# Item 11's cross maxima ahead of item 10's feed forward, behind the last self attention

## What was changed

In slot N the 16 cross maxima of item 11 stand at points 35 to 38, four at each, in place of spread over points 35 to 55. Their splitting follows at point 39, their turning at 40 and their copy at 41, ahead of the feed forward's burst at point 42. In slot N SyncE sends the rows of the maxima ahead of the result of item 10. In slot 13 the first cross values wait for item 10's feed forward to be added (c2_x), as they use the bank from which it is read. All other slots are as before.

```diff
--- before.py
+++ after.py
@@ -320,13 +320,21 @@
             n, a = (s + 1, p - A_FROM) if p >= A_FROM else (s, 64 - A_FROM + p)
             return (n, a) if item(n)[0] else (None, None)
 
+        def cross_at(s, p):
+
+            return [u for u in range(16) if (XA_LAST if s == N else XA_AT)[u] == p]
+
+        def cross_turn(s):
+
+            return XA_LAST[15] + 2 if s == N else XM_TURN
+
         MAX_BANK, MAX_FREED, held = {}, {}, {}
         for s in range(-1, N + 1):
             turn = 0
             for p in range(POINTS):
                 units = [("a_used", 64 * n + a) for n, a in (maxima_at(s, p),) if n is not None]
-                if item(s - 1)[0] and p in XA_AT:
-                    units.append(("xa_used", 16 * (s - 1) + XA_AT.index(p)))
+                if item(s - 1)[0]:
+                    units += [("xa_used", 16 * (s - 1) + u) for u in cross_at(s, p)]
                 for kind, u in units:
                     if item(s - 1)[0] and XA_AT[0] <= p <= XA_AT[-1]:
                         bank = (BANK_A[1], BANK_A[0], BANK_1)[turn % 3]
@@ -588,12 +596,14 @@
                     self_rows_in(s + 1, 0)
                 if s == -1:
                     unroll(3)
+                if s == N:
+                    max_rows_in((QX, QX), mTx, S["xa_mT"], n1, S["xa_rows"])
                 if B * (NL - 2) <= s - 2 < N:
                     b = s - 2 - B * (NL - 2)
                     sp.wait_ge(S["c2_x"], 2 * (s - 1))
                     sp.dma_start(out[b].rearrange("(t p) c -> p t c", p=P), xs[:, T * b:T * b + T, :]).then_inc(
                         S["stored"], 16)
-                if item(n1)[0]:
+                if item(n1)[0] and s < N:
                     max_rows_in((QX, QX), mTx, S["xa_mT"], n1, S["xa_rows"])
                 if item(s + 2)[0]:
                     queries_in(s + 2, 0)
@@ -963,7 +973,7 @@
                         if 2 * n + half:
                             act.wait_ge(half_rows(1 - half), 32 * (n + half))
                         rows_out(mT, turn_bank(n, half), S["a_mTps"], 2 * n + half, S["a_mT"], 24)
-                if l1 and p == XM_TURN + 1:
+                if l1 and p == cross_turn(s) + 1:
                     rows_out(mTx, BANK_1, S["xa_mTps"], n1, S["xa_mT"])
                 if item(s)[0] and p == 3:
 
@@ -1190,6 +1200,8 @@
                 pe.wait_ge(S["xb_exp"], 16 * n + 4 * quad + 4)
                 if quad == 0:
                     pe.wait_ge(S["xb_kv"], 2 * n + 2)
+                    if n == N - 1:
+                        pe.wait_ge(S["c2_x"], 2 * n)
                     pe.wait_ge(S["v_in"], 2 * min(n + 3, N))
                 if quad == 2:
                     pe.wait_ge(S["xb_u"], 2 * n + 1)
@@ -1498,9 +1510,9 @@
                         pe.wait_ge(S["c1_h"], n1 + 1 + 2 * B)
                         mm(PS[:, BANK_1, :], w(f"cq{l1}"), H1[:, :]).then_inc(S["x_qps"], 1)
                 if l1:
-                    if p in XA_AT:
-                        cross_maxima(n1, XA_AT.index(p))
-                    if p == XM_TURN:
+                    for u in cross_at(s, p):
+                        cross_maxima(n1, u)
+                    if p == cross_turn(s):
                         parts_turned(m3x, BANK_1, S["xa_m"], n1, S["xa_mTps"])
                 if l2:
                     quad, k = divmod(p, 5)
@@ -1934,15 +1946,14 @@
                     if p == 17:
                         normed_out(b1, "c1", n1 + 2 * B, XN1, mv, rstd)
                 if l1:
-                    if p in XA_AT:
-                        u = XA_AT.index(p)
+                    for u in cross_at(s, p):
                         t, quarter = u // 4, u % 4
                         dve.wait_ge(S["xa_ready"], 16 * n1 + u + 1)
                         v.tensor_reduce(mnegx[:, t, 4 * quarter:4 * quarter + 4],
                                         PS[:, MAX_BANK["xa_used", 16 * n1 + u], 0:4 * NC].rearrange(
                                             "p (j n) -> p j n", n=NC), AX.X,
                                         ALU.max, negate=True).then_inc(S["xa_used"], 1)
-                    if p == XA_AT[15] + 1:
+                    if p == (XA_LAST if s == N else XA_AT)[15] + 1:
                         dve.wait_ge(S["xa_used"], 16 * n1 + 16)
                         maxima_parts(mnegx[:, :, :], m3x, S["xa_m"], n1)
                 if l2:
@@ -2034,6 +2045,7 @@
 M_PARTS = (44, 12)
 M_TURN = (47, 17)
 XA_AT = (35, 36, 37, 38, 39, 40, 41, 43, 45, 46, 49, 50, 52, 53, 54, 55)
+XA_LAST = tuple(35 + u // 4 for u in range(16))
 XM_TURN = 58
 FF_UP = (36, 37)
 BURST = 42
```

## The computation

```python
x_norm = modulate(_ln(x), shift_a, scale_a)
qkv = x_norm @ W_qkv + b_qkv
...
attn_w = jax.nn.softmax(jnp.einsum('bhqd,bhkd->bhqk', q, k) * scale, axis=-1)
x = x + gate_a[:, None] * (attn_out @ W_proj + b_proj)
q_c = _ln(x) @ W_qc + b_qc
kv_c = _ln(context) @ W_kvc + b_kvc
...
c_attn_w = jax.nn.softmax(jnp.einsum('bhqd,bhsd->bhqs', q_c, k_c) * scale, axis=-1)
x = x + (c_attn_out @ W_cproj + b_cproj)
x_norm2 = modulate(_ln(x), shift_m, scale_m)
h = jax.nn.gelu(x_norm2 @ W_mlp1 + b_mlp1)
x = x + gate_m[:, None] * (h @ W_mlp2 + b_mlp2)
```

## The kernel as it stood

| | before |
|---|---|
| time, median of 3 (lowest to highest) | 1700.95 us (1699.57 to 1701.69) |
| time of the profiled execution | 1703.14 us |
| span of the profiled execution | 1701.2 us |
| TensorE (PE) busy | 1381.9 us, 81% |
| VectorE (DVE) busy | 1121.2 us, 66% |
| ScalarE (ACT) busy | 924.2 us, 54% |
| GpSimd (POOL) busy | 483.2 us, 28% |
| mean granted TensorE clock | 0.874 |

### One profiled run, no edit

One profiled execution on the slowest core, in us unless ns is written; L12 is line 12 of the kernel. 1 busy time (PEld: TensorE's weight loads), 2 busy tenths in 40 slices (PEclk: granted clock), 3 DMA queues, 4 the chain that ended last, 5 costly groups with the idle time before them and its releaser, 6 DMA issues.

```text
span 1701.2 us, 29521 instructions
## 1 busy us (share of the span) xinstructions
PE 1381.9 (81%) x10550; PEld 615.1 (36%) x10550; DVE 1121.2 (66%) x4007; ACT 924.2 (54%) x1711; POOL 483.2 (28%) x643
## 2 busy tenths in 40 slices
PE   3554667676747799999999999999999999998856
PEld 3433545453323233333343333333333333333322
DVE  2467787885778577867667676777777777763231
ACT  0114454544631355566666666666666766677623
POOL 3153333332260305040414141414141413201010
PEclk9675555557968899999999999999999999999976
DMA  6341213103031302011212121212121121201010
GB/s 219 40 74 27 34 21 39 21 3 49 1 83 44 84 22 57 13 45 14 41 24 41 25 41 24 41 24 39 27 36 29 32 34 27 39 9 24 12 26 6
DMA packets 63842, 63.50 MB, mean 37 GB/s; under 512 B 25699, under 2 KB 58083, under 8 KB 62456
## 3 DMA queue, kind: packets, MB, share of 16 engines
q1 hardware_dynamic: 49344, 43.28, 14.3%
q0 software_dynamic: 13248, 14.08, 4.4%
q10 hardware_dynamic: 1104, 4.26, 0.7%
HBM read 15.67 MB, written 1.05 MB: 10 GB/s over the span
## 4 chain that ended last, share of the span: by engine, by line
PE 47%; DVE 12%; issue 11%; ACT 5%; POOL 2%; DMA 1%; SPq 1%; POOLq 0%; DVEq 0%; ACTq 0%
PE PS L1054 42%; DVE minus_max L1766 4%; PE PS L1114 4%; DVE out_normed L1746 1%; ACT probs L821 1%; DVE stats L1734 1%; DVE ctx_keys_stacked L1763 1%; ACT hidden L828 1%; DVE cross_minus_max L1941 1%; ACT out_channels L809 1%; POOL rstd L624 1%; DVE x_state L1752 1%; PE PS L1258 1%; POOL room L732 1%; DMA weights<-in_const_rows 0%
## 5 line engine op out<-in xcount | busy, mean ns | idle before, releaser
L821 ACT ACTIVATE probs<-PS 128x512 f32<-128x512 f32 x768 | 450.1, 595 | 306.4 <-PE PS L1054 299.6
L1766 DVE TENSOR_REDUCE minus_max<-PS 128x1 f32<-128x512 f32 x512 | 347.2, 686 | 185.3 <-PE PS L1054 182.6
L1054 PE MATMUL PS<-probs,values 128*32 128x256 f32 (+1 forms) x4096 | 274.9, 366 | 0.0
L624 POOL TENSOR_TENSOR rstd<-ve,minus_half 128x4 f32<-128x4 f32 x48 | 49.3, 1027 | 732.6 <-DVE ve L1741 732.6
L1763 DVE CUSTOM_DVE_ANT_0 ctx_keys_stacked<-PS,self_bias 128x512 bf16<-128x512 f32 x256 | 171.9, 688 | 97.4 <-PE PS L1054 95.9
L1054 PE MATMUL PS<-room 128*128 128x512 bf16 (+1 forms) x392 | 143.7, 382 | 5.2 <-DVE minus_max L1766 2.6
L828 ACT ACTIVATE hidden<-PS 77x512 f32<-77x512 f32 x192 | 111.8, 592 | 55.0 <-PE PS L1054 54.9
L1054 PEld LDWEIGHTS PS<-probs,values 128*32 128x32 f32 (+1 forms) x4096 | 86.1, 119 | 141.1 <-issue 83.6
L1054 PE MATMUL PS<-out_channels,weights 128*128 128x512 f32 x184 | 102.5, 668 | 17.0 <-ACT out_channels L809 9.1
L1054 PE MATMUL PS<-k_stacked,q_stacked 48*64 48x64 bf16 (+1 forms) x704 | 88.8, 281 | 29.7 <-DVE minus_max L1849 14.7
L1941 DVE TENSOR_REDUCE cross_minus_max<-PS 128x4 f32<-128x308 f32 x192 | 89.2, 471 | 32.2 <-PE PS L1054 29.0
(11 more groups left out here) (214 smaller groups left out, 2377.4 us busy)
## 6 DMA issues: line engine op xcount, KB each, us to landing
room<-room SPq DMA_DIRECT2D x96, 64.0 KB
room<-qk_parts SPq DMA_DIRECT2D x144, 32.0 KB
k_stacked<-qk_parts POOLq DMA_DIRECT2D x144, 32.0 KB, 3.3
room<-qk_parts POOLq DMA_DIRECT2D x144, 32.0 KB, 3.4
weights<-in_wpack ACTq DMA_DIRECT2D x1, 3200.0 KB
q_stacked<-qk_parts SPq DMA_DIRECT2D x48, 64.0 KB
k_stacked<-qk_parts SPq DMA_DIRECT2D x48, 64.0 KB
room<-out_rows SPq DMA_DIRECT2D x48, 64.0 KB
```

What stands on the lines that cost most here:

```text
L624: g.tensor_tensor(rstd_[:, :], ve_[:, :], mhalf[:, :], ALU.pow).then_inc(done, 1)
L821: a_.activation(GP[:, 4 * (grp % 2) + p % 4, :], PS[:, EXP_BANK["b_exp", u], :], ACT.Exp).then_inc(S["b_exp"], 1)
L1054: return t_.matmul(o, a, m, start=start, stop=stop, **kw)
L1766: v.tensor_reduce(mneg[:, t, 2 * j + i:2 * j + i + 1], PS[:, MAX_BANK["a_used", 64 * n + a], :], AX.X, ALU.max, negate=True).then_inc(S["a ...
```

## A guess before measuring

Behind the last self attention one chain, item 10's feed forward and item 11's cross attention, bounds the end. Scores 2.3 us earlier plus about 1 us from the clock make 3.3 us: 1697.6 us, range 1695.3 to 1700.0.

## Timing with the edit

The edit hardly moved the run time (-0.49%).

| | before | after |
|---|---|---|
| time, median (runs) | 1701.32 us (6) | 1694.05 us (6) |
| lowest to highest | 1699.57 to 1705.33 us | 1690.88 to 1696.9 us |
| time of the profiled execution | 1703.14 us | 1696.9 us |
| span of the profiled execution | 1701.2 us | 1695.1 us |
| mean granted TensorE clock | 0.874 | 0.873 |

The ratio is 0.9951, with a 95% interval of 0.9936 to 0.9966: 8.3 us faster, between 5.8 and 10.9. The forecast had 3.3 us, and its range ended at 1695.3 us, above the measured median.

The account below looks back on a forecast made before the run.

Parts of the forecast that it names:

- The main cause: Tail behind the last self attention: rows' transfer, about 3.6 us from copy to scores, runs under the feed forward.
- the length of the chain to the scores: First cross maxima (1631.75) to item 11's cross scores: scores start near 1650.6 against 1652.87, 2.3 us earlier.
- the sixteen reductions of the maxima with two up projections among them: VectorE, slot 12: reductions 6.4 us, up projections 2.00 us each starve it; last reduction 8.7 to 9.6 us after 1631.75.
- The other terms: Behind the reductions: splitting, turning, copying 2.3 us; GELU table 1.28; GELU 0.78; down projections 3.8; eviction and turning 1.5.
- the gain by the clock: First cross quads: TensorE arrives without its idle stretch and should see the full clock, an estimated 1 us more.
- the low clock of 0.62: Kernel before: mean granted TensorE clock in the stretch with the 4.21 us wait for the rows' transfer.
- The two terms: Tail of the kernel: scores 2.3 us earlier and about 1 us from the clock, together 3.3 us.
- The new wait for item 10's addition: First cross values, slot 13: the wait is met before the first exponentials are done.
- The GELU table's load: Chain to the scores: now loaded behind the copy of the turned maxima, 1.28 us.
- The exponentials' table load: Ahead of the first exponentials: hides under the turning and the first scores.
- The price of the rows' transfer: Between the maxima's copy and the cross scores: about 3.6 us, run under the feed forward afterwards.
- The feared loss: Feed forward: short maxima matmuls leave TensorE's clock low, scores near 1657, about 1705 us; slower given 0.06.

## Looking back

### Why the prediction was wrong, and where it was right

**The main cause is as it was forecast: the maxima's rows are sent early, and their transfer runs under the feed forward.** The rows go at 1642.14 us in place of 1649.31, and TensorE, which had idled 4.21 us for their transfer, goes straight from item 10's turned result to item 11's scores, which start 3.7 us earlier. With the maxima moved but their rows sent behind the result again, TensorE idled 4.81 us and the kernel took 1702.81 us against 1701.5 before: nothing was left of the gain. With the order of sending alone, the maxima in their old place, it took 1701.48 us. It takes both, the place and the order.

**The first step that failed is the length of the chain to the scores: it was put too long.** From the first maxima to item 11's cross scores the forecast added up 19.3 us, 2.3 less than before; the trace has 17.88 us, 3.7 less. Of the 1.4 us between the two, 0.95 lie in one term, the sixteen reductions of the maxima with two up projections among them: 9.65 us forecast (the middle of 9.2 to 10.1), 8.70 measured. The reductions themselves took 6.45 us, as forecast (6.4). What was mis-sized is how long the up projections keep VectorE waiting: the forecast priced both at 2.00 us, but VectorE waited 1.42 us behind the first and only 0.33 behind the second, which took 1.06 us, as the granted clock had risen from 0.50 to 1.00 at 1637.1. The other terms, 9.7 us together, measured 9.2.

**The second is the gain by the clock: it was put too low.** The forecast took 1 us for it, as TensorE would reach the scores without an idle stretch. That is about what one quad gains: at half clock the scores of two quads in a row start 4.65 us apart (1652.87 and 1657.52 before), at the full clock 3.54 (1653.09 and 1656.63 after). The four quads became 2.1 us shorter in the trace (18.1 to 16.0 us, at 0.87 of the full clock against 0.59), as the full clock lasted into the fourth quad. With the scores of the changed kernel put 3.7 us later by spare matmuls, 21.5 us behind the first maxima as in the kernel before, the kernel took 1697.58 us, against 1694.39 unaltered and 1702.19 before: 3.2 us for the earlier scores, and for the clock what is left, 3.7 us by the ratio to the kernel before (1.9 to 5.6).

**What lowers the clock was read too simply.** The forecast put the low clock of 0.62 down to the wait for the transfer. In the kernel before it had fallen near 1646.9 us, 1.8 us ahead of that wait, when TensorE had done the last maxima (1.18 us busy from 1644 to 1648) and stood until their parts were ready to be turned. With the maxima moved and their rows sent behind the result again it did fall in the wait, near 1649.1. The change takes away both. But with spare matmuls in the kernel before, which cut the idle time ahead of the scores to 0.65 us, the clock still fell in the second quad, at 1653.0, the quads took 17.9 us, and the kernel 1698.88 us against 1701.5 (ratio 0.9978 to 1.0004). So the forecast's reason for the full clock, no idle stretch, is shown for the first quad; why it lasts longer in the changed kernel stays open.

**The two terms make the miss.** 3.7 and 2.1 us and 0.3 us behind them are the 6.1 us between the two traces; the forecast had 3.3. The runs' ratio gives 8.3 us (5.8 to 10.9), and the traces agree with that when only the stretch that the change touches is compared, from the first maxima to the end of the span: 63.8 and 63.6 us in two traces of the changed kernel, 69.9 to 71.9 in the kernel before and in the three variants whose time could not be told from its own (rows sent behind the result, the order of sending alone, spare matmuls in the kernel before), 6.2 to 8.3 us more. The 71.9 are the trace with the order of sending alone, in which the clock stayed at 0.50 through the quads. What lies ahead of the first maxima does the same work in all these runs, and yet it ended between 1623.4 and 1631.4 us: most of the spread of the whole times comes from there.

**What else held, and what nearly did.** The new wait for item 10's addition cost nothing: the addition began at 1649.43, and the first cross values started at 1652.09, behind their exponentials, so on these no time was lost. The GELU table's load lies on the chain now, as forecast, and took 1.28 us. The exponentials' table load was to hide under the turning and the first scores, and does so but for 0.4 us: the first exponential began 0.77 us behind the first score, as the load ended (1648.70 and 1.28 us), and 0.41 us behind it where spare matmuls put the scores later. The price of the rows' transfer, in the kernel before, is the 2.0 us from the end of its issue (1650.87) to the scores (1652.87), beside the 1.56 us of issue. The Trainium skill, "SBUF — State Buffer", section "The DMA setup-cost knee", puts about 2 us on every transfer, however small, most of it the confirmation that the last byte has landed; the trace agrees with the 2 us and cannot show what they consist of.

**The feared loss did not come.** The forecast's way to slower was that the maxima's short matmuls leave TensorE at its low clock and stretch the feed forward by some 6 us. The granted clock, 0.50 at the first maxima, was 1.00 from 1637.1 to 1661, so the two up projections after the turning took 1.98 us and the down projections 3.7.

### What to carry to other kernels

Where a tail has nothing left to fill the engines, bring forward what ends in a transfer, and give the queue that sends it the order in which things come ready: the early maxima are worth nothing while their rows stand behind a result that comes later. A transfer that is waited for can cost twice, by the wait itself and by the clock that TensorE has lost when it goes on: with the rows sent late, 4.81 us of idling, and then a first quad whose scores took 1.98 us. Read the granted clock in short windows on both sides of the wait, as it may have fallen ahead of it: in the kernel before it fell 1.8 us ahead, and with the idle time there filled by spare matmuls the quads still took 17.9 us in place of 18.1. Size such a sum by the clock that the stretch will have, as the same up projection is 2.00 us at half clock and 1.06 at the full clock.

### What was not expected of the hardware

The idle time alone does not decide how long the full clock lasts. In the kernel before, spare matmuls cut TensorE's idle time ahead of the scores from 4.21 to 0.65 us, and yet the clock fell in the second quad and the quads took 17.9 us, in place of 18.1; in the three traces with the early maxima whose rows went ahead it lasted into the fourth quad, and they took 15.7 to 16.1 us. In these, too, it fell in the end although TensorE never idled for more than 1.52 us between the first scores and the fall. What the idle time goes with is the first quad: it ran at half clock in the three traces in which TensorE idled 4.2 to 4.8 us ahead of the scores, and at the full clock in the four in which it did not. The Trainium skill, "TensorE: Matmul & The Clock Gate", section "HAM oscillation — how this bites in real kernels", tells how a wait for a transfer leaves the array at half its clock for the work behind it; the changed kernel with its rows sent behind the result shows that (idle from 1647.98 us, the clock down near 1649.1, the first scores at 0.50). In the kernel before the clock was down ahead of its wait, and the falls within the quads have no such wait ahead of them. What sets them stays open here.
